# Routing the first 24 tiles beside attention's last steps in a one-core attention and expert kernel

## The chip, the cores and the metric

The kernel runs on one core of a Trainium2 chip. The metric is the time of one launch in microseconds (us), the median over several runs. A core has TensorE (PE, matrix products into PSUM, 8 banks of 512 float columns), VectorE (DVE), ScalarE (ACT), GpSimd (POOL) and SyncE (SP). Each engine works through its own list of instructions in order; they meet at semaphores. DMAs are issued from an engine's queue. TensorE's clock is granted at one of two levels, 1.2 or 2.4 GHz; the profile gives it as 0.50 or 1.00.

## What is computed

```
h = layernorm(x) * (1 + ca) + sa                   # x: 4 x 1024 rows of 256
q, v = h @ Wq.T, h @ Wv.T                          # state: running decay sum of v
x = x + ga * ((layernorm(q * state) * gamma + beta) * silu(h @ Wg.T)) @ Wo.T
h = layernorm(x) * (1 + cb) + sb
probs = softmax(h @ router_w + router_b)           # 8 experts, top 2, capacity 1229
buf[expert, pos] = h[token]                        # pos: rank of the token in its expert, k = 0 first
ye = gelu(buf @ W1[e] + b1[e]) @ W2[e] + b2[e]
x = x + gb * sum over the 2 choices of gate * ye[expert, pos]
```

The rank `pos` of a choice counts all earlier choices of the same expert: first all tokens' first choices, then all second choices. So positions of early tiles depend on no later tile.

## The kernel before

**Attention.** The 4096 rows are 32 tiles of 128 rows, worked in 16 groups of two tiles (GROUPS = 16). One software-pipelined loop, `sweep`, runs the same function `step(s, r)` on every engine; the steps s = 14 to 18 are written out, and work of group g is done at s = g - 2 up to g + 3. At s = 16 (GROUPS) VectorE does group 15's zg and zglo and, behind TensorE's output projection, x1 (`x` in the profile). At s = 17 it makes group 15's h rows (`h2_rows`), and at s = 18 its logits (`LG`). Every product in float32 is three matmuls of a high and a low half (lines 326 to 328 are in a helper, `product`).

**Routing.** `select` (VectorE) takes maximum, expert rank and one-hot `OH` of first (k = 0) and second (k = 1) choices. It runs for tiles 0 to 25 at s = 16 and for 26 to 31 after the sweep. Two matmuls with `OH` (512 columns: 64 tile columns J x 8 experts) count choices within and over tiles; a scan per expert makes `csum`; some small steps make `pos`, column `col` and row `lof` of each choice. Then eight groups of JC = 8 tile columns follow: VectorE makes `oheq` and `ohlo`, ScalarE (line 754) and, by turns, POOL and VectorE make the two halves of `ohcp`, and TensorE adds 8 matmuls per group (line 947) into the slot table. TensorE fills its waits with `spin(n)`, n matmuls whose result nobody reads. From the table VectorE makes `gidx` (rows to gather) and `sidx` (rows to scatter).

**Experts.** Each of the 8 experts has 10 tiles in three chunks of 4, 3 and 3. POOL gathers a tile per indirect DMA (`xg`), after copying the chunk's indices from `gidx` into `gcur`; scatters copy `sidx` into `scur` alike. TensorE transposes a chunk (`rows`), ScalarE and VectorE make the halves `hThi` and `hTlo`, then `up` makes 8 blocks of the hidden layer (blocks m and m + 4 share a bank, so block 4 needs block 0's gelu), ScalarE does the gelu, VectorE splits it, and `down` makes the output. `up` puts the next chunk's `rows` behind its fourth block.

**Weights.** Expert 0's W1 and W2 are loaded during attention. ScalarE makes their high halves at s = 17, and POOL (`split_first`) the low halves after the last h rows. SP loads expert 1's `W1raw` and `W2raw` only when all ten gathers of expert 0 have landed. ScalarE's list for an expert is: gelus of chunk 0, with `hThi` of chunk 1 in the middle, then the four pieces of the next expert's `W2hi`, then the gelus of chunk 1.

## Time and profile before

| | us |
|---|---|
| median of 3 runs | 668.2 (668.0 to 672.2) |
| the profiled execution | 666.3 |
| its span, first to last instruction | 664.6 |
| TensorE busy | 595.9 (90%) |
| VectorE busy | 459.2 (69%) |
| POOL busy | 395.2 (59%) |
| ScalarE busy | 270.8 (41%) |

The span falls into attention (to about 203 us), routing (to about 240), and the experts. In the timelines a row gives start, duration, engine, line and operation, output <- inputs, and in brackets how long the engine sat idle before it and what ended that. The chain of waits that ended last runs through TensorE for 64% of the span, VectorE 11%, POOL 9%.

### The profile page before, as it was taken

The page shows a single profiled execution, that of the slowest core. Times are in us where ns is not written, and L with a number is a line of the kernel's source. Part 1 is how long each engine was busy: PE and PEld are TensorE (multiplying, and loading weights), DVE is VectorE, ACT ScalarE, POOL GpSimd, SP SyncE. Part 2 cuts the span into 40 slices and gives each one's busy share as a digit, 9 for nine tenths or more (in the row PEclk, how much of TensorE's full clock was granted, in tenths as well). Part 3 has the DMA queues.
Part 4 walks back from the last instruction along what each step waited for, and adds up shares of the span by engine and source line. Part 5 has one row for each costly group of instructions (what it writes and reads, how often), then busy time and mean ns, then how long its engine had stood idle before and what let it go on. Part 6 is the DMA issues. An engine that isn't in the chain of part 4 may idle for free.

```text
span 664.6 us, 12419 instructions
## 1 busy us (share of the span) xinstructions
PE 595.9 (90%) x4086; PEld 552.6 (83%) x4086; DVE 459.2 (69%) x1059; ACT 270.8 (41%) x481; POOL 395.2 (59%) x462
## 2 busy tenths in 40 slices
PE   4877788888847978999999999999999999999994
PEld 2666788888845556998998998998998998999994
DVE  2775777777776814777877767987668877677653
ACT  4356565665541403543443423443415243433210
POOL 5278877877858447066565557666566754562223
PEclk9899999999976677999999999999999999999997
DMA  7469122122220127247347347557348455332213
GB/s 256 148 205 331 49 95 83 59 95 73 71 95 18 3 72 239 86 78 208 74 65 209 63 74 217 112 87 215 72 70 227 81 145 141 73 60 47 24 22 37
DMA packets 54298, 72.66 MB, mean 109 GB/s; under 512 B 9048, under 2 KB 45788, under 8 KB 53984
## 3 DMA queue, kind: packets, MB, share of 16 engines
q0 software_dynamic: 17488, 31.16, 24.4%
q1 hardware_dynamic: 35920, 39.16, 17.9%
q10 hardware_dynamic: 832, 1.58, 0.7%
q8 instruction: 35, 0.57, 0.4%
q14 instruction: 23, 0.19, 0.1%
HBM read 47.84 MB, written 24.04 MB: 108 GB/s over the span
## 4 chain that ended last, share of the span: by engine, by line
PE 64%; DVE 11%; POOL 9%; issue 9%; ACT 3%; DMA 2%; DVEq 1%; ACTq 0%; POOLq 0%; SPq 0%
PE psum L326 19%; PE psum L328 18%; PE psum L327 18%; PE psum L947 3%; PE psum L962 3%; PE psum L846 2%; POOL rs_xy L376 2%; DVE glo L1325 2%; DMA wraw<-attn_wT 1%; ACT z L692 1%; DVE W1lo L1308 1%; DVE st_y L351 1%; DVE ghi L1323 1%; DVE ysb L1154 1%; ACT yn L733 1%
## 5 line engine op out<-in xcount | busy, mean ns | idle before, releaser
L633 POOL DMA_INDIRECT out<-yb,scur x77 | 123.8, 1608 | 146.2 <-DVE yb L1297 134.5
L775 ACT ACTIVATE g<-psum,b1c 128x512 f32<-128x512 f32 (+2 forms) x168 | 101.7, 613 | 131.2 <-PE psum L328 127.3
L326 PE MATMUL psum<-W2hi,ghi 128*128 128x256 f32 (+1 forms) x536 | 151.9, 283 | 0.9 <-DVE yu L1293 0.9
L328 PE MATMUL psum<-W2hi,glo 128*128 128x256 f32 (+1 forms) x536 | 151.5, 283 | 0.0
L327 PE MATMUL psum<-W2lo,ghi 128*128 128x256 f32 (+1 forms) x536 | 151.2, 282 | 0.0
L326 PE MATMUL psum<-hThi,W1hi 128*128 128x512 f32 (+3 forms) x336 | 119.8, 356 | 2.9 <-issue 2.9
L328 PE MATMUL psum<-hThi,W1lo 128*128 128x512 f32 (+3 forms) x336 | 117.4, 349 | 0.0
L327 PE MATMUL psum<-hTlo,W1hi 128*128 128x512 f32 (+3 forms) x336 | 117.1, 348 | 0.0
L615 POOL DMA_INDIRECT xg<-token_rows,gcur x80 | 91.5, 1144 | 40.0 <-POOL gcur L608 21.8
L1325 DVE TENSOR_TENSOR glo<-g,ghi 128x512 fp32r<-128x512 f32 (+2 forms) x168 | 100.6, 599 | 5.8
L326 PEld LDWEIGHTS psum<-W2hi,ghi 128*128 128x128 f32 (+1 forms) x536 | 101.1, 189 | 1.8 <-DVE yu L1293 1.6
L327 PEld LDWEIGHTS psum<-W2lo,ghi 128*128 128x128 f32 (+1 forms) x536 | 101.3, 189 | 0.2
L328 PEld LDWEIGHTS psum<-W2hi,glo 128*128 128x128 f32 (+1 forms) x536 | 101.0, 188 | 0.0
L1323 DVE CAST ghi<-g 128x512 fp32r<-128x512 f32 (+2 forms) x168 | 66.2, 394 | 32.3 <-ACT g L775 30.5
L1293 DVE TENSOR_TENSOR yu<-psum,b2r 128x256 f32<-128x256 f32 x80 | 33.7, 422 | 69.4 <-PE psum L328 62.8
L326 PEld LDWEIGHTS psum<-hThi,W1hi 128*128 128x128 f32 x336 | 64.0, 190 | 8.3 <-issue 3.3
L328 PEld LDWEIGHTS psum<-hThi,W1lo 128*128 128x128 f32 x336 | 63.8, 190 | 5.3
L327 PEld LDWEIGHTS psum<-hTlo,W1hi 128*128 128x128 f32 x336 | 64.0, 191 | 4.7
L766 ACT ACTIVATE hThi<-psum 128x512 fp32r<-128x512 f32 (+2 forms) x48 | 22.0, 512 | 100.2 <-PE psum L962 76.8
L326 PE MATMUL psum<-hhi,whi 128*128 128x256 f32 x192 | 58.6, 305 | 2.2 <-issue 2.2
L327 PE MATMUL psum<-hlo,whi 128*128 128x256 f32 x192 | 54.7, 285 | 0.0
L328 PE MATMUL psum<-hhi,wlo 128*128 128x256 f32 x192 | 54.7, 285 | 0.0
(176 smaller groups left out, 1066.9 us busy)
## 6 DMA issues: line engine op xcount, KB each, us to landing
W1raw<-w SPq DMA_DIRECT2D x8, 1024.0 KB, 4.9
W2raw<-w SPq DMA_DIRECT2D x8, 1024.0 KB, 9.7
X<-x SPq DMA_DIRECT2D x16, 256.0 KB, 3.3
token_rows<-GB SPq DMA_DIRECT2D x16, 256.0 KB, 2.8
out<-x SPq DMA_DIRECT2D x16, 256.0 KB, 2.2
token_rows<-h SPq DMA_DIRECT2D x16, 256.0 KB, 2.6
out<-zeros SPq DMA_DIRECT2D x1, 1280.0 KB, 7.5
xg<-token_rows,gcur POOLq DMA_INDIRECT x80, 3.8
```

Of the source, the lines that this page charges most:

```text
L326: eng.matmul(dst, lh, rh, start=(i == 0), stop=False)
L327: eng.matmul(dst, lh, rl, start=False, stop=False)
L328: mm = eng.matmul(dst, ll, rh, start=False, stop=(i == n - 1))
L615: pool.indirect_dma_start(out=xg[o][:, t, :], out_offset=None, in_=rows_dram, in_offset=bass.IndirectOffsetOnAxis(ap=gcur[o][:, t:t + 1].b ...
L633: pool.indirect_dma_start(out=out, out_offset=bass.IndirectOffsetOnAxis(ap=scur[:, t:t + 1].bitcast(U32), axis=0), in_=yb[:, t, :], in_off ...
L766: act.activation(hThi[:, k, at(o, c)], psum[:, 6 + k, 0:n], ACT.Copy).then_inc(s_thi, 1)
L775: act.activation(g32[m % NG][:, 0:n], psum[:, m % 4, 0:n], ACT.Gelu_apprx_tanh, bias=b1c[:, e, m:m + 1]).then_inc(s_gelu, 1)
L947: mm = pe.matmul(psum[:, 2, 0:2 * NC], ohlo[:, n, :, j], ohcp[:, n, :, :, j].rearrange("p a c -> p (a c)"), start=(n == 0 and j == 0), sto ...
L962: tr = pe.transpose(psum[:, 6 + k, i * P:(i + 1) * P], xg[o][:, t0 + i, k * P:(k + 1) * P], ident[:])
L1293: v.tensor_tensor(u[0:M, :], psum[0:M, 4 + (TILES_BEFORE[c] + i) % 2, 0:D], b2r[0:M, e, :], ALU.add).then_inc(s_yu, 1)
L1323: v.tensor_copy(ghi[:, m, at(o, c)], g32[m % NG][:, 0:n]).then_inc(s_ghi, 1)
L1325: v.tensor_tensor(glo[:, m, at(o, c)], g32[m % NG][:, 0:n], f32(ghi[:, m, at(o, c)]), ALU.subtract)\
```

## The change

Tiles 0 to 23 of the first choices (TA = 24, three groups of tile columns, NE = 3) are counted and positioned at s = 16, with tables of their own; the other 40 tile columns (JL) after the sweep as before. The second selection of those tiles moves from s = 16 to behind the sweep, with the first one-hot group behind it. ScalarE makes both halves of `ohcp` for the three early groups, the second one in eight pieces of 80 elements; VectorE makes it for all five late groups, and POOL for none. Group 15's h rows are two instructions per tile instead of three. The low halves of expert 0's weights are made by VectorE, W1's behind the one-hots and W2's behind the index table. The gathers and scatters read `gidx` and `sidx` without a copy. The spins are 4, 8 and 24 instead of 10, 24 and 24. Expert 0's first chunk is transposed, halved and multiplied in two parts of two tiles, for its first four blocks.

```diff
-    TA = TILES - 3 * TG
+    JC = 8
+    TA = 24
+    NE = TA // JC
+    JL = J - TA
...
+        FIRST = 2
+        def gathered(e, o, c):
+            return 16 * (CHUNKS[c][1] * (e // 2 + 1) - (FIRST if (o, c) == (0, 0) else 0))
...
@@ SP @@
-            for c, (_, n, _) in enumerate(CHUNKS):
-                sp.wait_ge(s_gat[0][c], 16 * n)
+            sp.wait_ge(s_first, 16 * FIRST)
+            for c in range(NCH):
+                sp.wait_ge(s_gat[0][c], gathered(0, 0, c))
...
@@ POOL @@
             sweep(pool, step)
-            pool.wait_ge(s_h2, TG * GROUPS)
-            for i in range(4):
-                split_first(i)
...
-            for n in range(0, J // JC, 2):
-                js = slice(n * JC, n * JC + JC)
-                pool.wait_ge(s_oh, 2 * n + 1)
-                pool.tensor_tensor(ohcp[:, n, 1], oheq[:, n], jp1[:, js].unsqueeze(1).broadcast_to([P, NC, JC]),
-                                   ALU.mult).then_inc(s_ohj, 1)
...
-                pool.tensor_copy(gcur[o][:, t0:t0 + n], gidx[:, e, t0:t0 + n]).then_inc(s_gcur, 1)
-                pool.wait_ge(s_gcur, NCH * e + c + 1)
...
-                        in_offset=bass.IndirectOffsetOnAxis(ap=gcur[o][:, t:t + 1].bitcast(U32), axis=0),
-                        bounds_check=TOKENS - 1, oob_is_err=False).then_inc(s_gat[o][c], 16)
+                        in_offset=bass.IndirectOffsetOnAxis(ap=gidx[:, e, t:t + 1].bitcast(U32), axis=0),
+                        bounds_check=TOKENS - 1, oob_is_err=False)\
+                        .then_inc(s_first if e == 0 and t < FIRST else s_gat[o][c], 16)
...
@@ ScalarE @@
+            def times_row(n):
                 act.wait_ge(s_oh, 2 * n + 1)
-                act.activation(ohcp[:, n, 0], oheq[:, n], ACT.Copy, scale=pcol[:, 0:1]).then_inc(s_ohp, 1)
+                _, oheq, ohcp = onehots(n)
+                act.activation(ohcp[:, 0], oheq, ACT.Copy, scale=pcol[:, 0:1]).then_inc(s_ohp, 1)
+            for n in range(NE):
+                times_row(n)
+                _, oheq, ohcp = onehots(n)
+                for j in range(JC):
+                    act.activation(ohcp[:, 1, :, j], oheq[:, :, j], ACT.Copy, scale=float(n * JC + j + 1))\
+                        .then_inc(s_ohj0, 1)
+                if n == 0:
+                    act.wait_ge(s_dl, 1)
+                    act.activation(rm["ex"][:], rm["dl"][:], ACT.Exp).then_inc(s_exp, 1)
+            for n in range(NE, J // JC):
+                times_row(n)
...
@@ TensorE, step s == GROUPS, ahead of the output projection @@
+                    pe.matmul(psum[:, BV, 0:TA * E], before[:], first, start=True, stop=True).then_inc(s_cnt0, 1)
+                    pe.matmul(psum[:, BV, TA * E:2 * TA * E], onesb[:], first, start=True, stop=True).then_inc(s_cnt0, 1)
...
@@ TensorE, after the sweep @@
             pe.wait_ge(s_w1hi, 1)
-            spin(10)
+            spin(4)
+            slots(0)
             pe.wait_ge(s_ohd, 4)
             pe.wait_ge(s_rc, 13)
-            pe.matmul(psum[:, 0, :], before[:], ohf, start=True, stop=True).then_inc(s_cnt, 1)
-            pe.matmul(psum[:, 1, :], onesb[:], ohf, start=True, stop=True).then_inc(s_cnt, 1)
-            spin(24)
-            for n in range(J // JC):
...
+            pe.matmul(psum[:, BX, 0:JL * E], before[:], late, start=True, stop=True).then_inc(s_cnt, 1)
+            pe.matmul(psum[:, BY, 0:JL * E], onesb[:], late, start=True, stop=True).then_inc(s_cnt, 1)
+            for n in range(1, NE):
+                slots(n)
+            spin(8)
+            for n in range(NE, J // JC):
+                mm = slots(n)
             mm.then_inc(s_slots, 1)
             spin(24)
...
@@ TensorE, up, first chunk of expert 0 (q == 0) @@
+                    pe.wait_ge(s_thif, KD)
+                    pe.wait_ge(s_tlof, KD)
+                    for m in range(2):
+                        columns(psum[:, m, :], slice(m * P, (m + 1) * P), 0, FIRST * P, None)
+                    rows(e, o, c)
+                    for m in range(2, 4):
+                        columns(psum[:, m, :], slice(m * P, (m + 1) * P), 0, FIRST * P, None)
+                    pe.wait_ge(s_thi, KD)
+                    pe.wait_ge(s_tlo, KD)
+                    for m in range(4):
+                        columns(psum[:, m, :], slice(m * P, (m + 1) * P), FIRST * P, n, s_w1ps)
+                    rows(e, o, c + 1)
+                    hidden(full, range(KF // 2, KF))
...
@@ VectorE @@
+            def last_rows(g, q):
+                v.wait_ge(s_rs["h"], 3 * g + 2)
+                for t in range(TG):
+                    v.scalar_tensor_tensor(out=xn2[q][:, t, :], in0=x1[q][:, t, :], scalar=of(nms, "h", q)[:, t:t + 1],
+                                           in1=MB[:, b, 2, :], op0=ALU.add, op1=ALU.mult).then_inc(s_h2a, 1)
+                v.wait_ge(s_rs["h"], 3 * g + 3)
+                for t in range(TG):
+                    v.scalar_tensor_tensor(out=h2[q][:, t, :], in0=xn2[q][:, t, :], scalar=of(rss, "h", q)[:, t:t + 1],
+                                           in1=MB[:, b, 1, :], op0=ALU.mult, op1=ALU.add).then_inc(s_h2, 1)
...
@@ VectorE, step s == GROUPS, behind zglo @@
-                    select(slice(0, TA), 1)
+                    v.wait_ge(s_cnt0, 2)
+                    v.wait_ge(s_z, KD * GROUPS)
+                    positions(0, TA, by_tile(psum[:, BV, 0:TA * E], TA), by_tile(psum[:, BV, TA * E:2 * TA * E], TA),
+                              early_pos, early_of)
...
@@ VectorE, after the sweep @@
+            select(slice(0, TA), 1)
+            v.wait_ge(s_iob, 1)
+            onehot(0)
             for k in range(TOPK):
                 select(slice(TA, TILES), k)
...
+            expert_base(0, TA, TILES)
+            expert_base(1, 0, TILES)
+            onehot(1)
             v.wait_ge(s_cnt, 2)
...
+            positions(TA, JL, by_tile(psum[:, BX, 0:JL * E], JL), by_tile(psum[:, BY, 0:JL * E], JL), late_pos, late_of)
+            for n in range(2, J // JC):
+                onehot(n)
             link(v.tensor_copy(load[:], csum[:, J, :]))
+            for i in range(KD):
+                v.wait_ge(s_w1hi, i + 1)
+                v.tensor_tensor(W1lo[:, i, :], W1raw[:, i, :], f32(W1hi[:, i, :]), ALU.subtract).then_inc(s_w1lo, 1)
```

`positions` holds the scans, three passes over tile columns x experts and eight small steps, as they stood before; `onehot(n)` the comparisons of one group.

## Rows read from the trace of the kernel before

**Rows 1.** Busy time by stretch: start:end, length, busy us per engine (instructions), clock, DMA.
```profile
core 0: us, PE busy (x) PEld busy (x) DVE busy (x) ACT busy (x) POOL busy (x), PEclk, DMA share, GB/s
219.00:220.20 1.20, 1.20 (x5) 0.66 (x6) 1.20 (x4) 0.83 (x1) 0.00 (x0) 1.00 0.72 13
221.00:237.00 16.00, 16.00 (x57) 8.02 (x56) 9.70 (x15) 6.11 (x8) 4.59 (x3) 0.50 0.00 1
244.90:248.00 3.10, 0.00 (x0) 0.00 (x0) 0.00 (x0) 0.00 (x0) 2.01 (x4) 1.00 0.63 169
253.00:258.20 5.20, 5.20 (x12) 4.05 (x13) 1.12 (x2) 0.69 (x1) 3.71 (x5) 0.50 0.67 161
290.00:640.00 350.00, 348.34 (x2433) 333.60 (x2432) 258.81 (x564) 134.55 (x232) 195.62 (x171) 1.00 0.50 110
```

**Rows 2.** Timeline of TensorE, routing: spins, second count, slot matmuls.
```profile
202.94 4.44 PE L931 MATMUL psum<-W1hi 128*128 128x512 f32 x10
...
210.78 0.63 PE L939 MATMUL psum<-OH,onesb 128*128 128x512 bf16 x1
...
219.00 18.75 PE L947 MATMUL psum<-ohcp,ohlo 128*128 128x160 bf16 x64 [0.91 <-POOL ohcp L595]
```

**Rows 3.** Timelines of VectorE and POOL, end of attention and selection.
```profile
189.89 0.90 DVE L1107 SCALAR_TENSOR_TENSOR rt_lg<-OH,LG 128x208 f32<-128x208 bf16 x1
...
193.24 0.68 DVE L1193 TENSOR_TENSOR x<-X,psum 128x512 f32<-128x512 f32 x1
...
196.93 0.73 DVE L386 TENSOR_SCALAR xn<-x,nm_h,rs_h 128x256 f32<-128x256 f32 x2 [1.68 <-POOL rs_h L376]
...
203.12 0.18 DVE L1158 TENSOR_TENSOR LG<-psum,rb 128x16 f32<-128x16 f32 x1 [3.68 <-PE psum L885]
...
204.05 4.69 POOL L550 TENSOR_TENSOR W2lo<-W2raw,W2hi 128x1024 fp32r<-128x1024 f32 x2
...
204.19 2.31 DVE L1111 TENSOR_TENSOR rt_sc<-rt_eq,erank 128x48 f32<-128x48 f32 x1
...
206.77 2.03 DVE L1113 TENSOR_TENSOR OH<-rt_sc,rm_i 128x48 bf16<-128x48 f32 x1
...
209.65 0.21 DVE L1111 TENSOR_TENSOR rt_sc<-rt_eq,erank 128x48 f32<-128x48 f32 x1
...
211.19 5.46 POOL L588 TENSOR_TENSOR gates<-rm_se,minus 128x32 f32<-128x32 f32 x1
```

**Rows 4.** Timeline of VectorE, positions and the first one-hot.
```profile
211.52 1.54 DVE L1219 TENSOR_TENSOR_SCAN csum<-onesj,psum 128x64 f32<-128x64 f32 x8 [0.48 <-PE psum L939]
...
213.82 0.69 DVE L1222 TENSOR_TENSOR posb<-posa,OH 128x512 f32<-128x512 f32 x1
...
216.59 0.49 DVE L1239 TENSOR_TENSOR oheq<-iob,col 128x640 bf16<-128x640 bf16 x1
```

**Rows 5.** Timeline of ScalarE, routing.
```profile
210.48 0.23 ACT L751 ACTIVATE rm_ex<-rm_dl 128x32 f32<-128x32 f32 x1 [7.07 <-DVE rm_dl L1202]
217.11 0.83 ACT L754 ACTIVATE ohcp<-oheq,pcol 128x640 bf16<-128x640 bf16 x1 [6.40 <-DVE oheq L1239]
```

**Rows 6.** Timeline of POOL, expert 0's gathers and the index copies.
```profile
238.90 0.19 POOL L608 COPY gcur<-gidx 128x4 int32<-128x4 int32 x1 [9.64 <-DVE gidx L1254]
240.18 1.32 POOL L615 DMA_INDIRECT xg<-token_rows,gcur  x1 [1.09 <-issue]
241.81 1.01 POOL L615 DMA_INDIRECT xg<-token_rows,gcur  x1 [0.30 <-issue]
...
246.76 1.03 POOL L615 DMA_INDIRECT xg<-token_rows,gcur  x1 [0.88 <-POOL gcur L608]
```

**Rows 7.** Timelines of SP's queue, ScalarE and TensorE, expert 1's weights.
```profile
258.71 0.39 SPq L474 DMA_DIRECT2D W1raw<-w  x1
...
269.28 2.19 ACT L790 ACTIVATE W2hi<-W2raw 128x512 fp32r<-128x512 f32 x4 [1.18 <-DMA W2raw<-w]
271.38 1.03 ACT L775 ACTIVATE g<-psum,b1c 128x384 f32<-128x384 f32 x2
...
271.28 0.82 PE L962 MATMUL psum<-ident,xg 128*128 128x128 f32 x6
```

More of the change, by code:

```diff
@@ L536, in scale_wo @@
                 pool.tensor_tensor(wolo[:, b], wos[:], f32(wohi[:, b]), ALU.subtract).then_inc(s_wo, 1)
-            def split_first(i):
-                if i < KD:
-                    pool.wait_ge(s_w1, 16)
-                    pool.wait_ge(s_w1hi, i + 1)
-                    pool.tensor_tensor(W1lo[:, i, :], W1raw[:, i, :], f32(W1hi[:, i, :]), ALU.subtract)\
-                        .then_inc(s_w1lo, 1)
-                else:
-                    i -= KD
-                    h = slice(i * KF // 2, (i + 1) * KF // 2)
-                    pool.wait_ge(s_w2, 16)
-                    pool.wait_ge(s_w2hi, (i + 1) * WP // 2)
-                    pool.tensor_tensor(W2lo[0][:, h, :], W2raw[:, h, :], f32(W2hi[0][:, h, :]), ALU.subtract)\
-                        .then_inc(s_w2lo, WP // 2)
             def step(s, r):
@@ L984, in two_tiles, with columns @@
                     full(dst, ms, 2 * P)
+                def columns(dst, ms, a, b, done):
+                    product(pe, dst[:, a:b], [(W1hi[:, k, ms], W1lo[:, k, ms], hThi[:, k, at(o, c, a, b)],
+                                               hTlo[:, k, at(o, c, a, b)]) for k in range(KD)], done)
                 def full(dst, ms, w=n):
-                    product(pe, dst[:, 0:w], [(W1hi[:, k, ms], W1lo[:, k, ms], hThi[:, k, at(o, c, 0, w)], hTlo[:, k, at(o, c, 0, w)])
-                                              for k in range(KD)], s_w1ps)
+                    columns(dst, ms, 0, w, s_w1ps)
                 first, _, _ = CHUNKS[c]
-                if c != SPARE:
+                if q == 0:
+                    pe.wait_ge(s_thif, KD)
[11 more added lines that the diff above has]
+                    hidden(full, range(KF // 2, KF))
+                elif c != SPARE:
                     hidden(full, range(KF // 2))
@@ new lines, in onehot @@
+            def onehot(n):
+                of, first = (early_of, 0) if n < NE else (late_of, NE)
+                js = slice((n - first) * JC, (n - first + 1) * JC)
+                ohlo, oheq, ohcp = onehots(n)
+                v.tensor_tensor(oheq, iob[:, 0:NC, :], of["col"][:, js].unsqueeze(1).broadcast_to([P, NC, JC]),
+                                ALU.is_equal).then_inc(s_oh, 1)
+                v.tensor_tensor(ohlo, iob[:], of["lof"][:, js].unsqueeze(1).broadcast_to([P, P, JC]),
+                                ALU.is_equal).then_inc(s_oh, 1)
+                if n >= NE:
+                    v.wait_ge(s_oh, 2 * n + 1)
+                    v.tensor_tensor(ohcp[:, 1], oheq, jp1[:, n * JC:(n + 1) * JC].unsqueeze(1).broadcast_to([P, NC, JC]),
+                                    ALU.mult).then_inc(s_ohj, 1)
@@ L1353, in expert @@
                         outputs(e, o, 1)
+            for i in range(2):
+                h = slice(i * KF // 2, (i + 1) * KF // 2)
+                v.wait_ge(s_w2hi, (i + 1) * WP // 2)
+                v.tensor_tensor(W2lo[0][:, h, :], W2raw[:, h, :], f32(W2hi[0][:, h, :]), ALU.subtract)\
+                    .then_inc(s_w2lo, WP // 2)
             v.wait_ge(s_idx, 1)
```

207 lines of the change are left out of this document (121 added, 86 removed).

## The prediction

> **What bounds the kernel.** I read the stage table first, then the timelines of each engine from 180 to 275 us, then the waits. From 290 to 640 us TensorE is busy 348.34 of 350.00 us [rows 1]: the expert phase is TensorE's own work, and nothing in the change removes a matmul of it. What can move the end is when that phase starts, and whether it then runs without a hole. Between attention's last tiles and the second chunk of expert 0 the work is a serial chain. It goes: last h rows, logits, selection, counts, positions, one-hots, slot matmuls, index table, gathers, first up projection. Each term below is a piece of that chain.
>
> **The slot matmuls are the largest piece.** 64 of them take 18.75 us [rows 2], 0.293 us from start to start. In the first stretch the granted clock was 1.00, in the second 0.50, and the pace is the same [rows 1]. So their price is 0.293 us each at either clock. The first waited for POOL's product; behind it none waited again. A spin matmul of 512 columns, by contrast, follows the clock: ten take 4.44 us at 0.50 [rows 2], 0.425 us each.
>
> **The change, term by term (before to after; plus is earlier).**
>
> *a. Last h rows.* Three pairs of VectorE instructions, the first 0.73 us, run from 196.93 us, held by POOL's rs_h, a power [rows 3]. After, there are two pairs, and the first needs only nm_h, which is ready before that power starts. That gives 0.8 (the power with its gaps) + 0.85 (a pair with its wait) = 1.65 us. Against it, the early positions now stand ahead of the last x1 on VectorE, where the second early selection stood, six steps that began at 189.89 and let x1 start at 193.24 us [rows 3], 3.35 us. The positions are eight scans (1.54 us for eight of 64 columns [rows 4], about 1.2 for 24), three passes over 192 columns at 0.40 with their gaps (between 0.69 for 512 columns [rows 4] and 0.21 for 48 [rows 3]) and the small steps, 1.15. That is 3.55 us if uncontended. One pass multiplies two SBUF tiles beside POOL's last full h rows, and may be held 0.7 us. I take 0.5 us of delay, between 0.2 and 0.9. Term a: **+1.15**.
>
> *b. Last logits to counts.* Before, from the end of the last logits' row at 203.30 [rows 3] to the first scan at 211.52 us [rows 4], 8.2 us. Two of the selection's steps were held by POOL's W2lo subtraction: 2.31 and 2.03 us [rows 3] where an equal one later took 0.21. With the weights on VectorE after the one-hots, POOL is idle here, and 4.2 us vanish. They are spent again. The second early selection (six steps of 0.38, between the same rows, 2.3 us) and the first one-hot (0.45 us to its oheq [rows 4]) now follow the last logits. Then ScalarE makes the products: one of 0.83 us, and eight new ones of 80 elements. Bounds for one are 0.17 us (a 32-element one took 0.23 [rows 5], with about 0.06 overlapped) and 0.27 (interpolated to 0.83 us for 640 elements [rows 5]). I take 0.20, as it is nearest the short row, so 1.6. Then TensorE runs slots(0), 2.35 us, and only behind it the counts, 0.85 us (two of 320 columns; the 512 column one takes 0.63 [rows 2]). Sum: 2.3 + 0.45 + 0.05 + 2.4 + 2.4 + 0.85 = 8.45 us. VectorE meanwhile does the late selections (eleven steps of about 0.25 us), the expert bases and onehot(1), and is free 0.8 us before the counts. The late counts are therefore queued behind slots(0), which waits for ScalarE. Term b: **-0.2**.
>
> *c. Late positions.* Before 211.52 to 216.59 us, 5.07 us [rows 4]. For 40 columns: scans 1.35, three passes over 320 elements 3 x 0.53, small steps 1.2, so 4.2. **+0.85**.
>
> *d. To the first slot matmul behind the positions.* Before, 2.4 us lay between the first oheq at 216.59 [rows 4] and the first slot matmul at 219.00 [rows 2]. After, oheq 0.45, then ScalarE 0.83 + 1.6 for group 2, which makes 2.95. **-0.55**.
>
> *e. Slot matmuls on the path.* Groups 0 and 1 (16 matmuls) lie beside VectorE's work. Group 2 (2.34 us) does not, nor the new spin(8) behind it, and then come 40 matmuls, 11.72 us. The spins start after a stretch with only slot matmuls and idle time, in which the granted clock falls to 0.50 [rows 1]. At 0.425 they cost 3.4 us, at full clock they would cost 1.7. I take 3.4. That is 17.45 us against 18.75. **+1.3**.
>
> Terms a to e: the slot matmuls end 2.55 us earlier, at about 235.2 us.
>
> *f. First gather.* Before, the copy found gidx at 238.90, and the gather started at 240.18 [rows 6]: 1.28 us. Without the copy I price it as the other gathers' start behind a wait, 0.88 us [rows 6]. That is +0.4. VectorE's two W2lo subtractions (1.2 us each) now lie beside these gathers, and W2lo on POOL and steps on VectorE held each other [rows 3]. I take off 0.3, bounds 0 and 0.6. **+0.1**.
>
> *g. Between chunks of gathers.* Each copy and its wait stood 0.88 us ahead of the next gather [rows 6], where gathers in a row stand 0.30 apart. Two such gaps inside expert 0 become about 0.7 and 0.8 us shorter, so the tenth gather lands **+1.5** earlier than the first one's shift.
>
> *h. The first chunk in two halves.* The first two tiles are there two gathers (2.6 us [rows 6]) before the fourth. TensorE starts up about 4.7 us earlier, and would be through expert 0's first chunk some 4 us sooner relative to the first gather. But behind that chunk ScalarE makes W2hi of expert 1, and this already waits 1.18 us for W2raw's transfer [rows 7]. SP issues that transfer only when all ten gathers have landed. It is issued 0.5 us behind W1raw at 258.71 [rows 7] and lands 10.5 us after that. ScalarE's queue holds it ahead of the gelu of the second chunk, and TensorE needs that gelu for the fifth block. Before, TensorE reached this place at 271.28 plus 0.7 us of transposes, and the gelu of 271.38 was done at that moment [rows 7]: no hole. Measured from the first gather's start this was 31.8 us, and after it is 31.8 - 1.5 = 30.3 for the gelu. TensorE starts up at about 8.0 (before 12.8). With the clock at 0.50 for the first 5.2 us, as before, it ends four blocks at 16.5, eight at 22.7, and chunk 1's four with the transposes at 27.6; at full clock all through, at 24.7. So it stands 2.7 to 5.6 us ahead of the gelu. So the halves bring nothing of their own. The resumption moves with the tenth gather, by 2.55 + 0.1 + 1.5 = **+4.15**. The cover of VectorE's W1lo (2.4 us) is the slot matmuls; without that cover it would cost its 2.4 us.
>
> *i. The clock.* The hole is new. An idle of 3.10 us was followed by the granted clock 0.50, and from 253.00 to 258.20 us dense matmuls still ran at 0.50 [rows 1], that is at 1.2 of 2.4 GHz. In such a stretch half the time is lost: 2.6 us for 5.2. A shorter one, like the ten spins' 4.44 us [rows 2], costs some 2. Before, the first up projection paid this too, but after the change that payment lies inside the wait for W2raw. If the clock falls in the new hole: **-2.0**.
>
> Sum: 4.15 - 2.0 = 2.15, in round numbers 2.2 us. The profiled execution took 666.3 us around its span of 664.6, 1.9 below the median of 668.2. The span comes out at 662.4, the profiled execution at 664.1, and the median at 668.2 - 2.2 = **666.0 us**.
>
> **A rule against the change.** After the change, POOL's power for the gates starts near 209.3 us beside onehot(1) and the late positions. The row of before has the power 5.46 us long [rows 3], and in it VectorE's product of two SBUF tiles took 0.69 us [rows 4], the pace of the steps around it, so I charge nothing. The Trainium skill (SBUF — State Buffer, section Who interferes with whom) says that a VectorE instruction with two SBUF inputs and a GpSimd instruction that reads SBUF exclude each other for the whole instruction. The held steps at 204.19 and 206.77 agree with it, the product beside the power does not. By it, the sum would be rival 3.
>
> **Rivals.**
> 1. *No clock drop in the hole* (the hole may be too short for it): gain 4.2, **664.0 us**. Against it: a hole of 2.7 us or more is near the idle of 3.10 us after which the clock was at 0.50 [rows 1]. Chance 0.23.
> 2. *W2raw doesn't bind, or the spins run at full clock.* If the load lands ahead of the gelu, because fewer gathers share the queues with it, term h gives some 3 us more and there is no hole: 4.15 + 2.85 = 7.0 us, **661.2 us**. For it: part of the 10.5 us is time in which gathers of expert 1 share the DMA engines. Against it: after the change those gathers come closer, not fewer. Chance 0.12.
> 3. *POOL's power holds VectorE* from 209.3 to 214.8 us: onehot(1) ends near 215.5 instead of 209.75, and the positions start 5 us late. That gives 4.15 - 5.15 - 2.0 = -3.0, **671.2 us**, slower than before. It decides as soon as one two-input step of onehot(1) or of the positions starts inside the power and is held. Chance 0.08.
> 4. *The strided products of 80 elements cost more*, say 0.4 us each: groups 0 and 2 each add 1.6 on the path, so 2.2 - 3.2 = -1.0, **669.2 us**. Chance 0.07.
>
> My forecast has 0.50.
>
> **Range.** It reaches over rivals 1 and the forecast with its own bounds (a: 0.7; e: 1.7; f: 0.3; i: 0.6), from 662.2 to 669.2. That leaves out rivals 2 and 3. About 1% (6.7 us) is what a measurement of this kernel can tell from no change. Only rival 2 comes beyond it on the fast side, and the fast edge of rival 1 with spins at full clock: 0.14. Slower than 674.9 needs rival 3 together with another: 0.04. The rest is 0.82.
>
> **What would show it.** In the profile after: no VectorE step above 1 us between logits and counts; slots(0) ahead of the counts on TensorE; group 2 and eight spins of 0.425 us ahead of the last 40 slot matmuls, which end 2.5 us earlier. The first gather comes 0.9 us behind gidx. ScalarE's W2hi of expert 1 is idle 4 us or more for W2raw. TensorE has a hole of 2.7 to 5.6 us in expert 0's second chunk, with the clock at 0.50 behind it. Wrong if that hole isn't there, if POOL's power stretches a VectorE step, or if the eight ScalarE products take over 2.2 us.

## The result, and the profile after

| | before | after |
|---|---|---|
| median, us | 668.1 (20 runs) | 671.46 (20 runs, 668.85 to 1169.31) |
| the profiled execution, us | 666.3 | 669.93 |
| its span, us | 664.6 | 668.2 |

One of the 20 runs of the kernel after took 1169.31 us; the median hardly feels it, and the ratio is taken without that run. The ratio is 1.0041, with an interval from 1.0026 to 1.0056: slower by 0.4%. By the medians the change costs 3.4 us. That is within the 1% that the prediction called no change, but the forecast was 666.0 with a range from 662.2 to 669.2. The result lies outside the range and on the other side of the time before.

First the page of the kernel after: busy time of each engine, and the shares of the chain that ended last.

```profile
span 668.2 us, 12423 instructions
PE 591.4 (89%) x4090; PEld 550.3 (82%) x4090; DVE 457.2 (68%) x1083; ACT 279.4 (42%) x507; POOL 360.5 (54%) x407
...
PE 52%; DVE 5%; DMA 3%; issue 1%; ACT 1%; POOL 0%; ACTq 0%; DVEq 0%; SPq 0%
```

POOL lost 35 us of work and ScalarE gained 9, and neither says anything about the time. Transfers are 3% of the chain, where they were 2%. That is a faint sign: the shares of this chain add up to 62% only, where those before added up to 99%.

Next the timeline of TensorE, from the last logits into expert 0 (start, duration; idle time and its releaser in brackets). It answers to [rows 2] and [rows 7].

```profile
209.59 2.48 PE L957 MATMUL psum<-early_ohcp,early_ohlo 128*128 128x160 bf16 x8 [4.91 <-ACT early_ohcp L746]
...
214.80 2.48 PE L957 MATMUL psum<-early_ohcp,early_ohlo 128*128 128x160 bf16 x8 [2.19 <-ACT early_ohcp L746]
221.56 2.49 PE L957 MATMUL psum<-early_ohcp,early_ohlo 128*128 128x160 bf16 x8 [4.28 <-DVE late_oheq L1214]
223.63 3.63 PE L945 MATMUL psum<-W1hi 128*128 128x512 f32 x8
227.10 11.81 PE L957 MATMUL psum<-late_ohcp,late_ohlo 128*128 128x160 bf16 x40
...
249.03 0.36 PE L337 MATMUL psum<-hThi,W1hi 128*128 128x256 f32 x1 [1.46 <-DVE hTlo L1369]
...
274.53 0.69 PE L337 MATMUL psum<-hThi,W1hi 128*128 128x384 f32 x1 [7.95 <-ACT g L783]
```

The order is the one that the prediction described: group 0 ahead of the counts, groups 1 and 2 apart, eight spins, forty slot matmuls at 0.295 us each. But group 0 starts only at 209.59 us, held by ScalarE's last piece, and the hole in expert 0's second chunk is 7.95 us. The row at 221.56 is group 2. It names `late_oheq`, which ended at 221.42 us; group 2 doesn't read that tile, but ScalarE's last piece for it ended at 221.42 as well (218.38 + 3.04, below).

The timeline of ScalarE shows both causes. It answers to [rows 5] and to the W2hi row of [rows 7].

```profile
205.68 0.83 ACT L740 ACTIVATE early_ohcp<-early_oheq,pcol 128x640 bf16<-128x640 bf16 x1 [4.83 <-DVE early_oheq L1214]
206.41 3.04 ACT L746 ACTIVATE early_ohcp<-early_oheq 128x80 bf16<-128x80 bf16 x8
...
218.38 3.04 ACT L746 ACTIVATE early_ohcp<-early_oheq 128x80 bf16<-128x80 bf16 x8
...
271.82 2.19 ACT L798 ACTIVATE W2hi<-W2raw 128x512 fp32r<-128x512 f32 x4 [9.24 <-DMA W2raw<-w]
273.92 1.98 ACT L783 ACTIVATE g<-psum,b1c 128x384 f32<-128x384 f32 x4
```

Eight pieces take 3.04 us, 0.38 each on average; once they run, a new one starts every 0.36 us. Each is longer by itself, as the group of the line shows (fastest, median, slowest in ns), so each overlaps with the ones behind it:

```profile
L746 ACT ACTIVATE early_ohcp<-early_oheq x24: 543/845/853, 206.4 to 220.6; 128x80 bf16<-128x80 bf16 x24
```

ScalarE sat idle 9.24 us for W2raw, where it waited 1.18 us before [rows 7]. TensorE's wait names ScalarE's gelu (L783) as its releaser, but the gelu was queued behind W2hi, and W2hi behind the transfer. One step further along the chain has to be read.

The timeline of VectorE, for [rows 3] and [rows 4]:

```profile
202.81 0.17 DVE L1272 TENSOR_TENSOR LG<-psum,rb 128x16 f32<-128x16 f32 x1 [3.68 <-PE psum L892]
...
205.16 0.48 DVE L1214 TENSOR_TENSOR early_oheq<-iob,early_col 128x640 bf16<-128x640 bf16 x1
...
212.64 1.61 DVE L1189 TENSOR_TENSOR_SCAN csum<-onesj,csum,psum 128x40 f32<-128x40 f32 x8 [1.95 <-PE psum L968]
214.82 0.49 DVE L1196 TENSOR_TENSOR late_posb<-late_posa,OH 128x320 f32<-128x320 f32 x1
217.07 0.54 DVE L1214 TENSOR_TENSOR early_oheq<-iob,early_col 128x640 bf16<-128x640 bf16 x1
```

The steps of 2.31 and 2.03 us are gone, as predicted. VectorE is instead idle for 1.95 us ahead of the scans: the late counts (L968) wait in TensorE's queue behind group 0, which waits for ScalarE.

Last, the stage table (start:end, length, busy us per engine, clock, DMA share, GB/s), for [rows 1]:

```profile
core 0: us, PE busy (x) PEld busy (x) DVE busy (x) ACT busy (x) POOL busy (x), PEclk, DMA share, GB/s
249.00:255.40 6.40, 6.37 (x52) 6.29 (x53) 1.84 (x5) 2.43 (x5) 4.88 (x6) 1.00 0.69 188
266.60:271.60 5.00, 0.00 (x0) 0.00 (x0) 0.00 (x0) 0.00 (x0) 0.00 (x0) 0.97 0.65 230
271.70:274.50 2.80, 0.00 (x0) 0.00 (x0) 0.00 (x0) 2.68 (x6) 0.00 (x0) 0.50 0.00 0
274.60:278.00 3.40, 3.40 (x11) 3.40 (x12) 3.26 (x9) 2.56 (x6) 0.00 (x0) 0.50 0.00 0
290.00:640.00 350.00, 348.56 (x2435) 333.82 (x2434) 259.14 (x565) 135.64 (x234) 181.08 (x131) 1.00 0.51 111
```

From 290 us on nothing has changed. From 266.60 us no engine computes, and only the DMA engines work. Behind the hole matmuls run at 0.50, that is at 1.2 of 2.4 GHz. The first up projection, at 0.50 before, now runs at 1.00.

**The account.** Both traces are set side by side from group 14's x1, the last one ahead of the early positions. It starts at 183.18 us before and at 183.92 after, 0.74 us later. Plus is earlier.

| term | predicted | measured | from |
|---|---|---|---|
| a. last h rows | +1.15 | +1.06 | logits' end 203.30 to 202.98, less the late start |
| b. logits to scans | -0.2 | -1.44 | 8.22 became 9.66 us |
| c. positions | +0.85 | +0.64 | 5.07 became 4.43 |
| d. to the first slot matmul on the path | -0.55 | -2.08 | 2.41 became 4.49 |
| e. slot matmuls and spins | +1.3 | +1.40 | 18.75 became 17.35 |
| f. first gather | +0.1 | +0.20 | 2.43 became 2.23 |
| g. gathers of expert 0, first to the loads' issue | +1.5 | +0.55 | 18.53 became 17.98 |
| h. loads' issue to W2hi | 0 | -2.13 | 10.57 became 12.70 |
| i. clock, resumption to end | -2.0 | -1.06 | 392.61 became 393.67 |
| attention, up to group 14's x1 | 0 | -0.74 | 183.18 became 183.92 |
| sum | +2.15 | -3.60 | span 664.6 to 668.2 |

### The profile page after: what moved, and what is told of

It is laid out like the page before. It is cut to its first block, busy times and chain, and to the rows that moved or that the text cites. A ratio compares the mean times of both kernels' runs of the same rounds, so it can differ in the third digit from the quotient of the medians.

```text
span 668.2 us, 12423 instructions
## 1 busy us (share of the span) xinstructions
PE 591.4 (89%) x4090; PEld 550.3 (82%) x4090; DVE 457.2 (68%) x1083; ACT 279.4 (42%) x507; POOL 360.5 (54%) x407
## 4 chain that ended last, share of the span: by engine, by line
PE 52%; DVE 5%; DMA 3%; issue 1%; ACT 1%; POOL 0%; ACTq 0%; DVEq 0%; SPq 0%
PE psum L337 17%; PE psum L339 17%; PE psum L338 16%; PE psum L986 2%; DMA W2raw<-w 2%; DVE glo L1429 2%; DVE W1lo L1412 1%; DVE ghi L1427 1%; DMA xg<-token_rows,gidx 1%; DVE yu L1397 0%; ACT hThi L774 0%; POOL xg L599 0%; DVE hTlo L1379 0%; ACT W2hi L798 0%; DVE gs L1391 0%
## 5 line engine op out<-in xcount | busy, mean ns | idle before, releaser
L616 POOL DMA_INDIRECT out<-yb,sidx x77 | 122.2, 1587 | 183.6 <-DVE yb L1401 132.3
L783 ACT ACTIVATE g<-psum,b1c 128x512 f32<-128x512 f32 (+2 forms) x168 | 101.6, 612 | 127.0 <-PE psum L339 122.9
L337 PE MATMUL psum<-hThi,W1hi 128*128 128x384 f32 (+3 forms) x344 | 121.1, 352 | 9.6 <-ACT g L783 7.9
L339 PE MATMUL psum<-hThi,W1lo 128*128 128x384 f32 (+3 forms) x344 | 118.4, 344 | 0.0
L338 PE MATMUL psum<-hTlo,W1hi 128*128 128x384 f32 (+3 forms) x344 | 118.2, 344 | 0.0
L599 POOL DMA_INDIRECT xg<-token_rows,gidx x80 | 91.2, 1140 | 47.8 <-issue 47.2
L337 PEld LDWEIGHTS psum<-hThi,W1hi 128*128 128x128 f32 x344 | 65.4, 190 | 14.5 <-ACT g L783 8.2
L339 PEld LDWEIGHTS psum<-hThi,W1lo 128*128 128x128 f32 x344 | 65.3, 190 | 4.8
L338 PEld LDWEIGHTS psum<-hTlo,W1hi 128*128 128x128 f32 x344 | 65.6, 191 | 4.2
L774 ACT ACTIVATE hThi<-psum 128x384 fp32r<-128x384 f32 (+2 forms) x46 | 20.9, 509 | 81.6 <-PE psum L986 58.2
```

The source lines that it names most:

```text
L337: eng.matmul(dst, lh, rh, start=(i == 0), stop=False)
L338: eng.matmul(dst, lh, rl, start=False, stop=False)
L339: mm = eng.matmul(dst, ll, rh, start=False, stop=(i == n - 1))
L599: pool.indirect_dma_start(out=xg[o][:, t, :], out_offset=None, in_=rows_dram, in_offset=bass.IndirectOffsetOnAxis(ap=gidx[:, e, t:t + 1].b ...
L616: pool.indirect_dma_start(out=out, out_offset=bass.IndirectOffsetOnAxis(ap=sidx[:, e, t:t + 1].bitcast(U32), axis=0), in_=yb[:, t, :], in_ ...
L774: act.activation(hThi[:, k, at(o, c)], psum[:, 6 + k, 0:n], ACT.Copy).then_inc(s_thi, 1)
```

## The experiments

The theory was this: two parts of the change cost most of what the rest gains, ScalarE's eight pieces ahead of TensorE's queue, and W2hi's place ahead of the second chunk's gelu. Mended, each gives back its term. The rival: everything in front only moves a wait that the weights' transfers set, and nothing is to be had there. All kernels are the changed one with one edit, unless it is said otherwise. Each ratio is to the kernel before, whose median in these comparisons was 667.4 to 667.5 us. Where a difference to the changed kernel is given, it is to the 671.46 us above, and there the kernel before had 668.1. Set against each other by their ratios, the gains are 0.6 to 1.6 us smaller: 8.9 instead of 10.4 us in experiment 1, 3.0 instead of 4.5 in experiment 2, 16.8 instead of 18.4 in experiment 8.

**1. W2hi behind the second chunk.** In ScalarE's list for an expert:

```diff
-                    if c == 0 and not last:
+                    if c == (1 if first else 0) and not last:
                         w2_hi(e + 1)
```

> The changed kernel, with ScalarE's four pieces of expert 1's W2hi moved, in expert 0 alone, from behind chunk 0's gelus to behind chunk 1's. Theory: the load of W2raw (landed at 271.8 us of the span) held chunk 1's gelus in ScalarE's queue, and TensorE's hole of 7.95 us, with about 2 us of half clock behind it, is what the change lost. Then the hole is gone and the span falls from 668.2 to about 658.5, the ratio to the kernel before about 0.99. Rival: the hole only moves, since VectorE's W2lo pieces or the second layer need W2hi soon after; then the gain is under 3 us.

Measured: 661.07 us, ratio 0.9907 [0.9885, 0.9928], 10.4 us less than the changed kernel. ScalarE's row, and the waits of TensorE from 248 to 290 us:

```profile
275.44 2.19 ACT L798 ACTIVATE W2hi<-W2raw 128x512 fp32r<-128x512 f32 x4 [1.02 <-DMA W2raw<-w]
```
```profile
PE psum L995 <- DMA xg<-token_rows,gidx: 1.5, 1, 1.5
PE psum L337 <- DVE hTlo L1369: 1.5, 1, 1.5
```

The hole is gone, and the clock is 1.00 from 255 to 285 us. What was saved is the hole of 7.95 us and the half clock behind it, 9.65 us with experiment 3's 1.7. The span of this profile, 661.3 us, shows only 6.9 of it, since its loads were issued 3.3 us later (262.41 for 259.12). The transfer is as slow as it was (12.5 us for W2raw); it only holds nothing now.

**2. VectorE makes the products.** ScalarE's eight pieces are taken out; VectorE multiplies `oheq` by `jp1` for all groups, as it does for the late ones:

```diff
-                for j in range(JC):
-                    act.activation(ohcp[:, 1, :, j], oheq[:, :, j], ACT.Copy, scale=float(n * JC + j + 1))\
-                        .then_inc(s_ohj0, 1)
...
-                if n >= NE:
-                    v.wait_ge(s_oh, 2 * n + 1)
-                    v.tensor_tensor(ohcp[:, 1], oheq, jp1[:, n * JC:(n + 1) * JC].unsqueeze(1).broadcast_to([P, NC, JC]),
-                                    ALU.mult).then_inc(s_ohj, 1)
+                v.wait_ge(s_oh, 2 * n + 1)
+                v.tensor_tensor(ohcp[:, 1], oheq, jp1[:, n * JC:(n + 1) * JC].unsqueeze(1).broadcast_to([P, NC, JC]),
+                                ALU.mult).then_inc(s_ohj, 1)
```

> The changed kernel, with the second product of the three early one-hot groups as one VectorE instruction each (0.48 us), in place of eight ScalarE pieces (3.04 us) each. Theory: the pieces cost 2.0 us more on the path for group 0 (through the counts behind slots(0)) and more for group 2; the slot matmuls end about 4 us earlier (238.9 to 235), W2raw lands 4 us earlier too, and the time falls by 4 us to about 667.4, no faster than the kernel before. Rival: group 0's part is hidden beside VectorE's work, since VectorE gets 0.4 us more per group; gain 2 us.

Measured: 666.94 us, ratio 0.9996 [0.9981, 1.0011], 4.5 us less than the changed kernel. TensorE's timeline:

```profile
206.73 2.48 PE L950 MATMUL psum<-early_ohcp,early_ohlo 128*128 128x160 bf16 x8 [2.11 <-DVE early_ohcp L1212]
...
223.23 11.82 PE L950 MATMUL psum<-late_ohcp,late_ohlo 128*128 128x160 bf16 x40
```

The last logits land at the same time as in the kernel after (202.76 and 202.81 us). Group 0 starts 2.9 us earlier and the late slot matmuls 3.9 us earlier (223.23 for 227.10), and the resumption behind the hole (here 5.57 us) moves with them, 274.53 to 270.66. So the pieces were on the path twice. This also speaks against the rival: an earlier front does bring an earlier end, since the transfer is issued relative to it.

**3. Spins in the hole.** In `up`, behind the transposes of expert 0's third chunk:

```diff
                     rows(e, o, c + 1)
+                    if q == 1:
+                        for _ in range(34):
+                            pe.matmul(psum[:, 4, :], W1hi[:, 0, 0:P], W1hi[:, 0, 0:512], start=True, stop=True)
                     hidden(full, range(KF // 2, KF))
```

> The changed kernel, with 34 spin matmuls of 512 columns (0.213 us each, 7.2 us) in TensorE's hole of 7.95 us in expert 0's second chunk, ahead of its fifth block. Theory: the granted clock fell to 0.50 in the hole and stayed there for 4 us behind it; with the hole filled it stays at 1.00, and the time falls by 2 us. Rival: the clock costs nothing there, since ScalarE's gelus hold TensorE behind the hole anyway; then the time is the same, or up to 0.5 us more.

Measured: 669.71 us, ratio 1.0036 [1.0022, 1.0051]. The interval overlaps that of the changed kernel: of the 2 us expected, the medians show 1.8 and the ratios 0.3, so the time alone decides nothing. The stage table shows the mechanism:

```profile
265.20:273.30 8.10, 8.06 (x37) 6.34 (x35) 0.00 (x0) 2.31 (x5) 0.00 (x0) 1.00 0.50 174
273.70:277.20 3.50, 3.50 (x20) 3.50 (x21) 3.36 (x9) 3.08 (x7) 0.00 (x0) 1.00 0.00 0
```

With spins in the hole the 3.5 us behind it hold 20 matmuls at clock 1.00, where after it 3.4 us hold 11 at 0.50. From the resumption to the end of the span it is 392.0 us instead of 393.67. In experiment 6, where the clock also stays at 1.00, it is 392.05. The clock behind the hole is therefore worth 1.7 us in these profiles, near the 2.0 of term i.

**4. First chunk whole.** The two halves are undone on all engines: TensorE transposes four tiles and waits for all of `hThi` and `hTlo`.

```diff
-                    pe.wait_ge(s_thif, KD)
-                    pe.wait_ge(s_tlof, KD)
-                    for m in range(2):
-                        columns(psum[:, m, :], slice(m * P, (m + 1) * P), 0, FIRST * P, None)
...
-            first_rows()
+            pe.wait_ge(s_first, 16 * FIRST)
+            rows(0, 0, 0)
```

> The changed kernel, with expert 0's first chunk transposed, halved and multiplied whole again, as in the kernel before. Theory: the halves brought nothing, as TensorE waits for W2raw in any case. The hole shrinks from 7.95 us to about 2 to 4 and the time stays within 1 us; if the hole becomes too short for the clock to fall, it is up to 2 us faster. Rival: the halves brought about 4 us, and without them the time is 4 us longer.

Measured: 670.44 us, ratio 1.0037 [1.0019, 1.0056]: no difference to the changed kernel. TensorE's timeline:

```profile
253.10 0.77 PE L337 MATMUL psum<-hThi,W1hi 128*128 128x512 f32 x1 [2.64 <-DVE hTlo L1334]
...
275.68 0.69 PE L337 MATMUL psum<-hThi,W1hi 128*128 128x384 f32 x1 [3.96 <-ACT g L773]
```

Up starts 4 us later and the hole is 4 us shorter. The halves only moved TensorE's idle time from in front of up into the hole. A gain in front of a wait that something else sets is worth nothing.

**5. Index copies kept.** One suspicion for the slow loads was that expert 0's gathers, now without copies between them, bring expert 1's closer to the loads. POOL copies `gidx` into `gcur` again:

```diff
+                pool.tensor_copy(gcur[o][:, t0:t0 + n], gidx[:, e, t0:t0 + n]).then_inc(s_gcur, 1)
+                pool.wait_ge(s_gcur, NCH * e + c + 1)
...
-                        in_offset=bass.IndirectOffsetOnAxis(ap=gidx[:, e, t:t + 1].bitcast(U32), axis=0),
+                        in_offset=bass.IndirectOffsetOnAxis(ap=gcur[o][:, t:t + 1].bitcast(U32), axis=0),
```

> The changed kernel, with POOL's copy of each chunk's gather indices, and the wait on it, put back ahead of each chunk of gathers. In the changed kernel expert 1's two loads took 12.6 us from issue to W2raw's landing, before 10.5 us. Theory (crowding): gathers without gaps share the DMA engines with the loads. With the gaps back the loads are issued about 1.9 us later but take 10.5 us again, so W2raw lands at the same time and the kernel takes the same time within 1 us. Rival (no crowding): the loads take 12.6 us here too, and the time is 1.9 us longer.

Measured: 672.55 us, ratio 1.0069 [1.0042, 1.0096]. W1raw was issued at 260.43 us, and ScalarE's row is:

```profile
273.74 2.19 ACT L802 ACTIVATE W2hi<-W2raw 128x512 fp32r<-128x512 f32 x4 [11.52 <-DMA W2raw<-w]
```

That is 13.3 us from issue to W2hi, no less than the 12.7 after. The crowding theory, as it was priced, falls: with the spacing of before the loads landed as late as without it. The time agrees with the rival's 1.9 us more: 1.1 by the medians, 1.9 by the ratios, with intervals that overlap. The packets, under "What stays open", say that the spacing isn't without effect.

**6. Gathers behind the load.** POOL waits for W2raw ahead of expert 1's gathers:

```diff
                 for c in range(NCH):
+                    if first and c == 0:
+                        pool.wait_ge(s_w2, 16 * 2)
                     if not last:
                         gather(e + 1, 1 - o, c)
```

> The changed kernel, with expert 1's gathers held until its W2raw has landed. Theory: about half of the loads' 12.6 us is the seven gathers of expert 1 beside them; alone they take about 6 us, W2raw lands 6.5 us earlier, TensorE's hole shrinks from 7.95 us to under 2, the clock stays at 1.00 and the time falls by about 8 us to 662.7. Rival: the loads are slow by themselves (10 us or more alone), and the time falls by 2 us at most; or expert 1's gathers then come too late for TensorE at its first chunk.

Measured: 664.88 us, ratio 0.9958 [0.9941, 0.9975]. W1raw was issued at 258.53 us. ScalarE's row, TensorE's, and the stage table behind the hole:

```profile
266.84 2.19 ACT L800 ACTIVATE W2hi<-W2raw 128x512 fp32r<-128x512 f32 x4 [3.27 <-DMA W2raw<-w]
```
```profile
269.55 0.44 PE L337 MATMUL psum<-hThi,W1hi 128*128 128x384 f32 x1 [1.97 <-ACT g L785]
```
```profile
269.60:274.60 5.00, 5.00 (x31) 5.00 (x32) 4.83 (x12) 4.08 (x9) 3.78 (x5) 1.00 0.66 183
```

The two loads take 8.3 us alone and 12.7 beside the gathers, so gathers that share the DMA engines cost them 4.4 us. About 6 us had been expected for the loads alone, and 8 us off the time; 6.6 came. Behind a hole of 1.97 us the clock stayed at 1.00.

**7. VectorE's products, and no spins ahead of the late groups.** Experiment 2, and:

```diff
             for n in range(1, NE):
                 slots(n)
-            spin(8)
```

> The changed kernel with the early groups' second products on VectorE and without the eight spins ahead of the late slot matmuls. Against the run with the products alone (666.9 us): the spins stood on the path for 3.3 us, so the time is about 663.6. Rival: the slot matmuls wait for VectorE's one-hots instead, or the clock without the spins costs as much; then the gain is under 1 us.

Measured: 663.11 us, ratio 0.9925 [0.9894, 0.9956], 3.8 us less than experiment 2. The late slot matmuls start at 218.85 us and take the same time without the spins, 0.295 us each:

```profile
218.85 11.80 PE L950 MATMUL psum<-late_ohcp,late_ohlo 128*128 128x160 bf16 x40
```

They start 2.31 us behind group 2's start, where in experiment 2 they started 5.70 us behind it. So the spins cost 3.4 us and quickened nothing behind them. The hole of 5.78 us is still there.

**8. Three mends.** Experiments 1, 2 and 7 in one kernel.

> The changed kernel with three edits: early products on VectorE, no eight spins, expert 1's W2hi behind chunk 1's gelus in expert 0. If the terms add (4.5, 3.3 and 10 us off 671.5), about 653.5 us, ratio about 0.98 to the kernel before. If the W2 load still binds elsewhere, about 657.

Measured: 653.03 us, ratio 0.9789 [0.9758, 0.9821]. This beats both kernels, by 2.1% of the one before. ScalarE's W2hi, and the stage table in TensorE's first up:

```profile
263.81 2.19 ACT L794 ACTIVATE W2hi<-W2raw 128x512 fp32r<-128x512 f32 x4
```
```profile
241.20:246.00 4.80, 4.78 (x39) 4.69 (x40) 0.76 (x2) 0.90 (x3) 3.82 (x4) 1.00 0.73 189
```

W2hi waits for nothing, and TensorE is at clock 1.00 in the first up. The 18.4 us below the changed kernel are nearly the sum of the single mends: 10.4 from experiment 1 and 8.35 from experiment 7 make 18.75.

**9. The kernel before with W2hi behind.** Experiment 1's edit on the kernel before.

> The kernel before, with expert 1's W2hi moved on ScalarE from behind chunk 0's gelus to behind chunk 1's. Theory: before had no hole, W2raw came just in time, so the same edit that gave 1.5% on the changed kernel gives under 0.3% here (667.4 us stays within 2 us). Its profile is also a second sample of how long expert 1's two loads take in the kernel before (10.5 us in the first, 12.6 to 13 in kernels with the change). Rival: before's usual execution has a hole of 1 to 2 us too, and the gain is 2 us or more.

Measured: 666.4 us, ratio 0.998 [0.9962, 0.9998]. The same edit is worth 1 us here and 9 to 10 after the change. The place of W2hi cost almost nothing in the kernel before, as [rows 7] with its wait of 1.18 us says; the change made it the bound. With the edit on both sides, the change itself is a gain: 661.07 against 666.4 us.

**10. Three mends, first chunk whole.** Experiment 8 with experiment 4's edit.

> The three mends (653.0 us) with expert 0's first chunk whole again. Theory: with the hole gone the halves are worth what I had worked out for them without the wait for W2raw, 4 to 5 us, since the first half starts 2.6 us of gathers earlier and the clock is still up from the spins; so about 657.5 us. Rival: they are worth nothing here either.

Measured: 660.26 us, ratio 0.9874 [0.9846, 0.9903]. TensorE's timeline and the stage table:

```profile
247.71 0.76 PE L337 MATMUL psum<-hThi,W1hi 128*128 128x512 f32 x1 [2.64 <-issue]
```
```profile
247.70:252.00 4.30, 4.29 (x10) 3.43 (x11) 0.52 (x2) 0.69 (x1) 3.39 (x4) 0.50 0.73 186
```

The halves, worth nothing in experiment 4, are worth 7.2 us here (5.7 by the ratios), more than the 4 to 5 expected. Part is the earlier start. The rest is the clock: with all four tiles to wait for, TensorE stands idle for 4.0 us for gathers and 2.64 for the halves of the rows, and the first up then runs at 0.50. In experiment 8 it runs at 1.00.

**11. The weights' low halves on POOL.** `split_first` is put back behind POOL's sweep and VectorE's subtractions are taken out.

```diff
             sweep(pool, step)
+            pool.wait_ge(s_h2, TG * GROUPS)
+            for i in range(4):
+                split_first(i)
```

> The changed kernel with expert 0's W1lo and W2lo on POOL behind the sweep, as before. Theory: POOL's four subtractions (2.35 us each, from about 199 to 208.5) hold VectorE's two-input selection steps again, and the slot matmuls end 3 to 4 us later; the hole moves with them and the time is 3 to 4 us more, about 675. Rival: VectorE has slack there, since ScalarE's pieces hold the counts; then under 1 us.

Measured: 675.04 us, ratio 1.0099 [1.0069, 1.0129], 3.6 us more than the changed kernel. VectorE's timeline, and what POOL did:

```profile
204.72 1.06 DVE L1174 SCALAR_TENSOR_TENSOR rt_lg<-OH,LG 128x192 f32<-128x192 bf16 x1
...
206.21 2.00 DVE L1177 TENSOR_TENSOR rt_eq<-rt_lg,rm_m 128x192 f32<-128x192 f32 x1
208.24 2.38 DVE L1178 TENSOR_TENSOR rt_sc<-rt_eq,erank 128x192 f32<-128x192 f32 x1
```
```profile
205.53 4.88 POOL L562 TENSOR_TENSOR W2lo<-W2raw,W2hi 128x1024 fp32r<-128x1024 f32 x2
```

Two held steps are back beside POOL's two W2lo subtractions (a third, at 204.72, beside the end of W1lo), and they cost what term b counted as saved. So this part of the change is a gain. The Trainium skill (SBUF — State Buffer, section Who interferes with whom) has such pairs exclude each other, and these rows agree.

**12. Counts ahead of group 0.** On TensorE the late counts go ahead of the first slots:

```diff
             spin(4)
-            slots(0)
             pe.wait_ge(s_ohd, 4)
...
-            for n in range(1, NE):
+            for n in range(NE):
                 slots(n)
```

> The changed kernel with the late counts ahead of slots(0) on TensorE. Theory: the counts waited 2.8 us behind slots(0), and VectorE sat idle 1.95 us for them; with the order turned the positions start 1.9 us earlier and everything behind them moves with it, 1.9 us off 671.5. Rival: ScalarE's pieces for group 2 hold the slots anyway (its queue is free at 214.6, group 2's oheq comes at 217.6), which would leave under 0.5 us.

Measured: 668.74 us, ratio 1.0009 [0.9991, 1.0026], 2.7 us less than the changed kernel by the medians. VectorE's and TensorE's rows:

```profile
210.44 1.61 DVE L1188 TENSOR_TENSOR_SCAN csum<-onesj,csum,psum 128x40 f32<-128x40 f32 x8
```
```profile
219.32 2.50 PE L957 MATMUL psum<-early_ohcp,early_ohlo 128*128 128x160 bf16 x8 [2.21 <-DVE late_oheq L1213]
```

VectorE is no longer idle ahead of the scans. The scans start 2.2 us earlier, and so does group 2. This is term b's excess, had in another way than in experiment 2: the counts no longer stand behind a wait for ScalarE.

## Why the prediction was wrong

The distance from the forecast's +2.15 to the measured -3.60 is 5.75 us. By terms: b 1.24, d 1.53, h 2.13, g 0.95, the late start of attention 0.74, the rest together 0.1, and i 0.94 the other way.

**Steps a, c, e and f** held within 0.25 us each: the two-instruction h rows, the shorter positions, the spins at half clock (3.63 us for 3.4), the gather without its copy. In f that is luck. The gather started 1.20 us behind gidx and not 0.88, with VectorE's W2lo beside it and without (experiment 11), and the 0.3 us charged for W2lo didn't fall there but on the second gather. The price of 0.293 us for a slot matmul at either clock held again, at 0.295 in experiment 7.

**Steps b and d failed by one number**, the price of ScalarE's pieces. "I take 0.20, as it is nearest the short row, so 1.6." It was 0.38, 3.04 us for eight, above both bounds, which had come from 0.23 us for 32 elements and 0.83 for 640 [rows 5]. The prediction's own sign of being wrong, over 2.2 us for the eight, came true. Eight pieces at 0.18 us more, twice on the path, are 2.9 us; b and d together missed by 2.77. Rival 4 had this case at 0.4 us each, with a chance of 0.07. That chance was too small for what was known: 0.20 counted a pace in a row for a kind of instruction of which the trace held no run in a row. Still, with the pieces at 0.38 and all else as forecast, the sum would be 668.9 us, inside the range; steps g and h, above all, took it outside. Experiments 2 and 12 show the path, through group 0 and the counts behind it.

**The late counts behind slots(0)** were named as queued, correctly; the wait for ScalarE in between was priced too small.

**Step h had the right mechanism and a wrong size.** "ScalarE's W2hi of expert 1 is idle 4 us or more for W2raw" came out as 9.24, and the hole, predicted at 2.7 to 5.6 us, as 7.95. TensorE reached it 25.4 us behind the first gather, near the 24.7 priced for a full clock all through, but resumed at 33.4 instead of 30.3. The step that failed is the time of the loads, taken as unchanged: from their issue to W2hi it was 10.57 us before and 12.70 after. Experiments 1 and 9 show what the queue order costs: 9 to 10 us in the changed kernel, 1 us in the one before.

**Step g failed in part.** The gaps between chunks went (0.17 and 0.30 us for 0.88), but the second gather took 1.65 us instead of 1.01, beside VectorE's W2lo (1.01 again in experiment 11, where POOL makes W2lo earlier), and from the tenth's issue to the loads' issue it was 5.1 us instead of 4.6. Of 1.5 us 0.55 arrived. Experiment 5, with the copies back, was 1.1 us slower than the changed kernel, and the two intervals overlap.

**Step i** held in its mechanism. The clock was at 0.50 for 3.5 us behind the hole, and experiment 3 puts 1.7 us on it; in the account only 1.06 us show.

**The rivals.** No clock drop (rival 1) is refuted by the rows from 271.70 to 278.00 us. An early load (rival 2) is refuted by the 9.24 us. POOL's power holding VectorE (rival 3) would have given 671.2 us, which is near the result, and it is refuted all the same:

```profile
211.47 5.46 POOL L582 TENSOR_TENSOR gates<-rm_se,minus 128x32 f32<-128x32 f32 x1
```

This runs until 216.93 us, and late_posb, a product of two SBUF tiles at 214.82, took 0.49 us in it. A time that fits a rival shows nothing without its row. By the section of the Trainium skill named above the product would have been held until the power's end; this trace doesn't agree there.

**The range** was too narrow on the slow side. It ended at 669.2 us, which is rival 4 with nothing else missed, took no bound for the loads (they were given one value, from one profile), and joined no two misses on the same side.

**What stays open** is why the loads land later. From issue to landing W2raw took 10.0 and 10.3 us in the two kernels without the change, and 11.2 to 13.8 us in all eleven profiles with it in which the gathers ran beside it. The DMA issues of the kernel after from 240 to 273 us, with the median us to landing last:

```profile
W1raw<-w SPq DMA_DIRECT2D x1, 1024.0 KB, 7.2
W2raw<-w SPq DMA_DIRECT2D x1, 1024.0 KB, 12.2
xg<-token_rows,gidx POOLq DMA_INDIRECT x17, 4.3
```

The packets narrow it down. The rows are of the loads' queue: packets, MB, and share of the 16 DMA engines' time. The first is the kernel before in the 10 us from W1raw's issue (258.71 to 268.71), the second the kernel after (259.12 to 269.12), the third the kernel after in the next 6 us, the fourth experiment 5 in its first 10 us (260.43 to 270.43):

```profile
q1 hardware_dynamic: 1312, 2.10, 58.2%
```
```profile
q1 hardware_dynamic: 1114, 1.91, 53.5%
```
```profile
q1 hardware_dynamic: 198, 0.19, 9.5%
```
```profile
q1 hardware_dynamic: 1267, 2.06, 56.6%
```

Both kernels move about the same in those 10 us, 3.46 MB before and 3.41 after, gathers included. Before, the loads' packets are through and only gathers' packets are left. After, 0.19 MB of the loads is left, and it takes until 271.8 us, at a falling share of the DMA engines. So the load isn't slower as a whole: its last tenth comes late and thin, behind the gathers. With the copies back only 45 packets are late, but W2raw has landed only with the last of them.

Neither the copies (experiment 5), nor the halves (4 and 10: 13.8 and 13.0), nor the place of the subtractions (11: 12.5), nor the place of W2hi (1: 12.5) brings the 10 back. The gathers themselves are slower too, 4.3 us for 3.8 before. That they compete with the loads is shown by experiment 6; why the loads' packets end behind the gathers' after the change, and ahead of them before, is not.

## What to carry to other kernels

When a chain is shortened, look for the instruction further on that waits for a transfer issued relative to that chain, and see what is queued behind it on its engine: here a conversion of weights that nobody needed yet stood ahead of a gelu that TensorE needed, worth one microsecond before and nine or ten after. A small instruction repeated in a row is to be priced by a row of such a run, or else with a bound well above the interpolation; and an engine's spins, put in to keep its clock up, cost their whole length where the matmuls behind them don't run faster for it.

## What the runs showed of the hardware that was not expected

- An activation of 80 bf16 elements that are eight apart lasted 0.85 us in a row of eight, in which a new one started every 0.36 us; one of 640 elements took 0.83 us. Eight small ones cost 3.7 large ones.
- The granted clock outlasted an idle of 1.97 us on TensorE at 1.00, and was at 0.50 behind idles of 3.96 and 7.95 us. Behind the latter it stayed there for 3.5 us of dense matmuls.
- Two loads of 1 MB each took 8.3 us alone and 12.7 beside gathers. Of the latter, 1.91 of 2.10 MB were through in the first 10 us, and the last 0.19 MB took 2.7 us more.
- Beside POOL's subtractions of 128 x 1024, VectorE's steps of two SBUF inputs took 2.00 and 2.38 us instead of 0.36; beside POOL's power of 5.46 us one took 0.49 us, as its neighbours did.
